# A gated graph cell on one core: the last chunk's z, e, o, output turn and stores in two parts

**Trace summary.** One profiled execution on the slowest core, in us unless ns is written; L12 is line 12 of the kernel. 1 busy time (PEld: TensorE's weight loads), 2 busy tenths in 40 slices (PEclk: granted clock), 3 DMA queues, 4 the chain that ended last, 5 costly groups with the idle time before them and its releaser, 6 DMA issues.

```text
span 451.9 us, 10671 instructions
## 1 busy us (share of the span) xinstructions
PE 439.5 (97%) x3200; PEld 412.4 (91%) x3200; DVE 375.9 (83%) x644; ACT 207.8 (46%) x424; POOL 259.8 (57%) x266
## 2 busy tenths in 40 slices
PE   7899999999999999999999999999999999999992
PEld 6699999999999999999999999999999999999992
DVE  6878898888889888889888888988888988888873
ACT  2355445445435445544544544544454454455441
POOL 5777777565566555756556655655655665564000
PEclk9999999999999999999999999999999999999997
DMA  5545556655645555555555554555655465555105
GB/s 110 78 77 88 86 89 89 99 89 85 91 71 87 88 92 83 92 81 74 90 90 90 89 88 76 82 87 93 89 84 85 71 94 87 90 88 84 24 14 73
DMA packets 218289, 37.49 MB, mean 83 GB/s; under 512 B 213538, under 2 KB 215204, under 8 KB 218276
## 3 DMA queue, kind: packets, MB, share of 16 engines
q1 hardware_dynamic: 205744, 23.10, 38.0%
q0 software_dynamic: 8192, 13.15, 14.5%
q10 hardware_dynamic: 4340, 1.09, 1.1%
HBM read 27.85 MB, written 13.11 MB: 91 GB/s over the span
## 4 chain that ended last, share of the span: by engine, by line
PE 95%; DVE 1%; DMA 1%; issue 1%; POOL 0%; ACT 0%; POOLq 0%; DVEq 0%
PE ps_z L660 23%; PE ps_r L660 23%; PE ps_in L660 18%; PE ps_uh L645 14%; PE ps_hn L660 8%; PE ps_r L667 5%; PE ps_in L667 2%; PE ps_z L667 1%; DMA h_nat<-in_L_rec_emb_dram,idx_all 1%; DMA items_sb<-in_r_items_dram 1%; PE ps_in L625 0%; POOL h_nat L298 0%; DVE idx_all L425 0%; PE ps_uh L608 0%; DVE oT L494 0%
## 5 line engine op out<-in xcount | busy, mean ns | idle before, releaser
L298 POOL DMA_INDIRECT h_nat<-in_L_rec_emb_dram,idx_all x256 | 257.2, 1005 | 153.4 <-PE ps_uh L645 82.4
L373 ACT ACTIVATE r_sb<-ps_r 128x400 f32<-128x400 f32 x64 | 32.3, 505 | 192.4 <-PE ps_r L667 192.4
L645 PE MATMUL ps_uh<-AT,h_nat 64*128 64x150 f32 x1024 | 83.8, 289 | 1.3 <-DMA h_nat<-in_L_rec_emb_dram,idx_all 1.3
L557 DVE SCALAR_TENSOR_TENSOR t_sb<-ps_hn,bhn_sb,r_sb 128x400 f32<-128x400 f32 x64 | 39.4, 615 | 44.4 <-ACT r_sb L373 44.4
L645 PEld LDWEIGHTS ps_uh<-AT,h_nat 64*128 64x128 f32 x1024 | 74.9, 186 | 1.5 <-DMA h_nat<-in_L_rec_emb_dram,idx_all 1.5
L533 DVE TENSOR_TENSOR u_lo<-ps_uh,u_hi 128x800 fp32r<-128x800 f32 x64 | 62.8, 981 | 0.1
L352 ACT ACTIVATE u_hi<-ps_uh 128x800 fp32r<-128x800 f32 x64 | 55.1, 861 | 0.0
L660 PE MATMUL ps_in<-u_hi,C_hi 128*128 128x400 f32 x128 | 51.0, 398 | 0.0
L382 ACT ACTIVATE n_sb<-p_sb 128x400 f32<-128x400 f32 x64 | 34.5, 539 | 31.2 <-DVE p_sb L564 31.2
L524 DVE TENSOR_TENSOR hT_lo<-hT,hT_hi 128x400 fp32r<-128x400 f32 x64 | 36.8, 575 | 12.6 <-ACT hT L343 10.9
L667 PE MATMUL ps_z<-rs_bd,v_rows 64*128 64x200 f32 x128 | 45.5, 355 | 0.0
(11 more groups left out here) (100 smaller groups left out, 989.4 us busy)
## 6 DMA issues: line engine op xcount, KB each, us to landing
out_dram<-oT SPq DMA_DIRECT2D x126, 100.0 KB
A_sq<-in_r_A_dram SPq DMA_DIRECT2D x252, 39.1 KB
h_nat<-in_L_rec_emb_dram,idx_all POOLq DMA_INDIRECT x256, 3.3
w_ih_sb<-in_L_rec_w_ih_dram ACTq DMA_DIRECT2D x1, 384.0 KB, 3.6
out_dram<-oT ACTq DMA_DIRECT2D x2, 100.0 KB
w_hh_sb<-in_L_rec_w_hh_dram ACTq DMA_DIRECT2D x1, 192.0 KB, 4.0
A_sq<-in_r_A_dram ACTq DMA_DIRECT2D x4, 39.1 KB
items_sb<-in_r_items_dram SPq DMA_DIRECT2D x1, 100.0 KB, 2.4
```

Of the source, the lines that this page charges most:

```text
L298: pool.indirect_dma_start(out=h_nat[j][:, t, :], out_offset=None, in_=emb, in_offset=bass.IndirectOffsetOnAxis(ap=idx_all[:, at:at + 1], a ...
L373: act.activation(r_sb[par][:, :], ps_r[:, 0:CT], ACT.Sigmoid).then_inc(r_made, 1)
L557: dve.scalar_tensor_tensor(out=t_sb[par][:, :], in0=ps_hn[:, 0:CT], scalar=bhn_sb[:, 0:1], in1=r_sb[par][:, :], op0=ALU.add, op1=ALU.mult) ...
L645: last = pe.matmul(uh[:, g % 2], h_nat[j][rows, g, :], AT[j // 2][rows, :, at:at + 2, 0:PART], start=True, stop=True)
```

**Starting point.**

| | before |
|---|---|
| time, median of 3 | 453.74 us |
| profiled execution: its own time, its span | 453.73 us, 451.9 us |
| TensorE busy | 439.5 us, 97% of the span |
| VectorE busy | 375.9 us, 83% |
| ScalarE busy | 207.8 us, 46% |
| share of TensorE in the chain that ended last | 95% |
| stores `out_dram<-oT` | 128 of 100 KB: 126 issued by SyncE, 2 by ScalarE |
| first issue of the last pair's stores | 446.89 us from the start of the span |

**Reference program.**

```python
hidden = emb[items]                                       # 512 x 50 x 128
input_in  = A[:, :, :n] @ (hidden @ w_in.T  + b_in)  + b_iah
input_out = A[:, :, n:] @ (hidden @ w_out.T + b_out) + b_oah
gi = concatenate([input_in, input_out], axis=2) @ w_ih.T + b_ih
gh = hidden @ w_hh.T + b_hh
i_r, i_i, i_n = split(gi, 3, axis=2)
h_r, h_i, h_n = split(gh, 3, axis=2)
resetgate = sigmoid(i_r + h_r)
inputgate = sigmoid(i_i + h_i)                            # z in the kernel
newgate   = tanh(i_n + resetgate * h_n)                   # n in the kernel
out = newgate + inputgate * (hidden - newgate)            # n + z * d
```

**Patch.** It acts on the last chunk, c = 63. The nine matmuls that add the products of z run twice, on 200 columns each: the first half in `ps_z`, the second in the first bank of `ps_uh`. ScalarE makes z in two halves. VectorE makes e, o and the turn for the first half, then for the second; the first turn covers blocks 0 to 11 of 25 (384 columns), the second the other 13. SyncE stores the first blocks with four DMAs, and SyncE and ScalarE store the others with two each.

```diff
+    EARLY, LATE = slice(0, CT // SQ), slice(CT // SQ, NB)
...
+        def store_square(eng, k, hq, blocks=slice(0, NB)):
+            rows = out_pairs[bass.ds(k, 1), hq, :, blocks, :].rearrange("k t tb h -> (k t) tb h")
+            eng.dma_start(rows, oT[hq * SQ:hq * SQ + SQ, blocks, :]).then_inc(out_stored, 16)
...
             sp.wait_ge(outT_done, NP)
+            for hq in range(4):
+                store_square(sp, NP - 1, hq, EARLY)
+            sp.wait_ge(outT_done, NP + 1)
             for hq in range(2):
-                store_square(sp, NP - 1, hq)
-            sp.wait_ge(out_stored, 64 * (NCH // 2))
+                store_square(sp, NP - 1, hq, LATE)
+            sp.wait_ge(out_stored, 64 * (NP + 1))
...
-                act.activation(z_sb[par][:, :], ps_z[:, 0:CT], ACT.Sigmoid).then_inc(z_made, 1)
+                if number(c) and c + 1 >= NCH:
+                    half = CT // 2
+                    act.activation(z_sb[par][:, 0:half], ps_z[:, 0:half], ACT.Sigmoid).then_inc(z_made, 1)
+                    act.wait_ge(z_done, c + 2)
+                    act.activation(z_sb[par][:, half:CT], ps_uh[:, 0, half:CT], ACT.Sigmoid).then_inc(z_made, 1)
+                else:
+                    act.activation(z_sb[par][:, :], ps_z[:, 0:CT], ACT.Sigmoid).then_inc(z_made, 1)
...
-            act.wait_ge(outT_done, NP)
+            act.wait_ge(outT_done, NP + 1)
             for hq in range(2, 4):
-                store_square(act, NP - 1, hq)
+                store_square(act, NP - 1, hq, LATE)
...
+            def finish_halves(c, par):
+                for s, blocks in enumerate((EARLY, LATE)):
+                    at = slice(s * CT // 2, s * CT // 2 + CT // 2)
+                    dve.wait_ge(z_made, c + 1 + s)
+                    dve.tensor_tensor(e_sb[par][:, at], d_sb[par][:, at], z_sb[par][:, at], ALU.mult).then_inc(e_made, 1)
+                    dve.wait_ge(e_made, c + 1 + s)
+                    to = s * CT + par * CT // 2
+                    dve.tensor_tensor(o_sb[:, to:to + CT // 2], e_sb[par][:, at], n_sb[par][:, at], ALU.add).then_inc(o_made, 1)
+                    dve.wait_ge(o_made, c + 1 + s)
+                    if s == 0:
+                        dve.wait_ge(out_stored, 64 * (NP - 1))
+                    dve.transpose(oT[:, blocks, :].rearrange("p tb h -> p (tb h)"),
+                                  o_sb[:, blocks.start * SQ:blocks.stop * SQ]).then_inc(outT_done, 1)
...
+                if number(c) and c + 1 >= NCH:
+                    finish_halves(c, par)
+                    return
...
-            turn_out(NP - 1)
...
-                    last = pe.matmul(psum[:, 0:CT], w, x, start=first and n == 0, stop=ends and n == len(products) - 1,
+                    last = pe.matmul(psum[:, cols], w, x[:, cols], start=first and n == 0, stop=ends and n == len(products) - 1,
...
-                add_rows(j, ps_z, 1, 1, True, False).then_inc(z_rows_begun, 1)
+                add_rows(j, ps_z if more else ps_uh[:, 0, :], 1, 1, True, False).then_inc(z_rows_begun, 1)
...
-                add_rows(j, ps_z, 1, 0, False, False)
+                add_rows(j, ps_z, 1, 0, not more, False)
...
-                gate(ps_z, 1, of_u + of_h, first=False).then_inc(z_done, 1)
+                if more:
+                    gate(ps_z, 1, of_u + of_h, first=False).then_inc(z_done, 1)
+                else:
+                    for s, bank_of in enumerate((ps_z, ps_uh[:, 0, :])):
+                        gate(bank_of, 1, of_u + of_h, first=False, cols=slice(s * CT // 2, s * CT // 2 + CT // 2)).then_inc(z_done, 1)
```

More of the change, by code:

```diff
@@ L205, in number @@
             return isinstance(c, int)
-        def store_square(eng, k, hq):
-            rows = out_pairs[bass.ds(k, 1), hq, :, :, :].rearrange("k t tb h -> (k t) tb h")
-            eng.dma_start(rows, oT[hq * SQ:hq * SQ + SQ, :, :]).then_inc(out_stored, 16)
+        def store_square(eng, k, hq, blocks=slice(0, NB)):
+            rows = out_pairs[bass.ds(k, 1), hq, :, blocks, :].rearrange("k t tb h -> (k t) tb h")
+            eng.dma_start(rows, oT[hq * SQ:hq * SQ + SQ, blocks, :]).then_inc(out_stored, 16)
         def load_direction(eng, k, at_pair, d):
@@ L647, in aggregate, with gate @@
                 last.then_inc(agg_done, 1)
-            def gate(psum, g, terms, first=True, ends=True, low_of=None):
+            def gate(psum, g, terms, first=True, ends=True, low_of=None, cols=slice(0, CT)):
                 at = slice(g * H, g * H + H)
```

**Estimate beforehand.** The last chunk's serial chain (z matmuls, z, e, o, turn), then the last four stores, sets the end. Early stores gain 1.3 us, VectorE loses 0.1, leaving 1.2: forecast 452.5 us, range 452.0 to 453.2.

**After the run.** New time over old: 0.9976, so close to no change.

The changed kernel takes 452.69 us (median of 14 runs, 452.47 to 453.35), the kernel before 453.81 us (14 runs, 453.62 to 454.00). The ratio is 0.9976, with a 95% interval of 0.9968 to 0.9984: 1.12 us less by the medians, 0.7 to 1.5 us by the interval. The profiled execution took 452.64 us.

The account below looks back on a forecast made before the run.

Parts of the forecast that it names:

- TensorE's 200-column matmuls: Last chunk, TensorE: eighteen 200-column matmuls at 0.11 us take about 1.95 us; z's halves end near 443.3 and 444.3.
- The way to a slower kernel: Last chunk, TensorE: 200-column matmuls with 128 weight rows take about 0.3 us each; about 454.9 us; chance of slower 0.06.
- The head start: Last chunk, VectorE: the first e waits on d, not z, and starts near 444.17 instead of 444.63, gaining 0.46 us.
- VectorE's three added instructions: Last chunk, VectorE: they eat the whole head start and perhaps 0.1 us more; second turn ends near 446.95, against 446.86.
- What the early bytes are worth: Last stores: 192 of 400 KB issued 1.4 us earlier, at about 150 GB/s, bring the end 1.3 us nearer.
- The early part against the late one: Last stores: the early part, issued at 445.5, is through before the late part flows.
- a loss of up to 0.5 us: SyncE, last stores: if the four early ones hold it beyond 446.95, up to 0.5 us of the gain goes.

**Why the prediction was right, and which of its terms were not.**

The forecast was 452.5 us, within 452.0 to 453.2; measured were 452.69. The main cause of the gain is the early departure of the first 192 KB of the last 400 KB. With z, e, o and the turn in two parts but the stores put back whole, the kernel took 453.92 us against 453.99 for the kernel before on the same chip (ratio 0.9999, 0.9990 to 1.0008): without it there is no gain. Counted in the traces from the start of the last chunk's `ps_in` matmuls, the last turn ended after 5.80 us (before 5.81) and the span after 9.58 us (before 10.85), so the whole 1.27 us lie behind the turn.

- TensorE's 200-column matmuls. The step said 0.11 us each with 128 rows of weights, taken from matmuls with 64 rows. It holds: they start 0.09 to 0.12 us apart, and 18 of them run from 442.35 to about 444.5. The way to a slower kernel, 0.3 us each, did not come about. The second half of z was ready at 444.88, 0.8 us before VectorE wanted it.
- The head start. The step said that the first e is set free by d and not by z, 0.46 us earlier than before. It is 0.46: 3.58 to 3.12 us after the start of the last chunk's `ps_in` matmuls. With z alone put back in one piece the first e began 0.43 us later, the span after that start was 0.46 us longer, and the kernel took 453.08 us.
- VectorE's three added instructions. The step said that they eat the whole head start and up to 0.1 more. 200 columns take 0.37 us and the turns 0.58 and 0.61, within 0.01 of the estimates; the second turn ended 5.80 us after that start and 5.81 before. So they ate the head start and no more: 0.0 us were lost, not 0.1.
- What the early bytes are worth. This term was mis-sized. It took 150 GB/s, the rate of one full window, for the whole flow and let it end near 450.8, where the bytes ran until about 451.0; so it came to 1.3 us. Over its whole length, with its slow start and its thin end, the flow of before ran at 124 GB/s: 192 KB (197,000 bytes) are 1.6 us of that. The 1.6 is an estimate from that average. With two queues sharing the early stores the end of the span came about as much nearer, 1.6 us.
- The early part against the late one. The step said that the early part is through before the late part flows. This step failed. SyncE took 0.51 to 0.53 us from one issue to the next, though a store was half as large as before, so 48 KB each flowed at 96 GB/s. Its queue was not the limit: with 100 KB a store SyncE alone had moved 142 GB/s. By 448.0 about 146,000 of the 197,000 early bytes had moved, three stores of four, and the last store was issued at 448.20, 1.2 us behind the turn. The text named this as a loss of up to 0.5 us but left it out of the sum. With ScalarE issuing two of the four early stores, the traces show about 0.3 us of it back.

So the sum is 1.6 for the early bytes less 0.3 for the issues, 1.3 us; the forecast had 1.3 - 0.1 = 1.2. The traces' 1.6 and 0.3 are differences of the same spans as the 1.27, so they have to add up to it; what supports it independently is the estimate of 1.6 from the bytes. Two errors of 0.3 us cancelled: that the mechanism came true was no luck, that the figure came so close was. The runs show 1.12 by their medians, and their interval of 0.7 to 1.5 us holds 1.2 as well as 1.27.

What issuing costs is treated by the Trainium skill in "DMA: Bandwidth & Descriptors", section "Issuing engines are not separate DMA queues": several engines save only the time to initiate a DMA, which it calls usually small beside the DMA itself. The first half agrees with the trace of the kernel in which ScalarE issues two of the four early stores: the end came about 0.3 us earlier. The second does not hold at this size: an issue takes 0.51 us, and 48 KB at 132 GB/s, the mean of the changed kernel from 448.0 to 450.0, take 0.37.

Why the second half of z has a bank of its own is not measured in any run: with both halves in one bank, ScalarE would read it while TensorE writes it. The Trainium skill, "PSUM — Partial Sum Buffer", section "PSUM bank collisions raise a hardware error", says that the hardware does not arbitrate such a pair, even at disjoint columns. No run here shows it, and with 0.8 us of slack on that half the bank can hardly be worth time by itself; that is argued, not shown.

**What to carry to other kernels.**

At the end of a kernel the last stores are a stage of their own: here 5 us of 454 between the last turn and the end. Cutting the work ahead of them in two pays by the bytes that leave earlier. The work itself need not end sooner: here the three added instructions cost what the split of z gave, about 0.4 us. Before cutting stores smaller, compare the time of an issue with the time that its bytes need, and spread them over the issuing queues when the issue is the longer one.

**What the runs showed of the hardware.**

The issue time of a store hardly fell with its size. On SyncE it was 0.48 us (0.51 to 0.53 from start to start) for 384 or 416 pieces of 128 bytes, 0.53 for 800. The first issue after a pause took only 0.32 us on SyncE at either size. So small stores issued in series by SyncE left the DMA engines partly idle: 96 GB/s at 48 KB each, 142 GB/s at 100 KB each. And the flow of one group of stores averages less than its best window: 124 GB/s over 400 KB, with windows at up to 167.
